# Moving the wait for landed blocks from GpSimd to VectorE, with two reorderings of VectorE's work

### What is the reference?

```python
h = tok(x, quantum_params, post_w, post_b)         # gather, circuit, ev @ post_w.T + post_b
h = h + attn(layernorm(h), W_qkv, b_qkv)           # softmax(q k^T / sqrt(192)) v, per batch of 512
n = layernorm(h)
topk_scores, topk_idx = top_k(n @ Wg, 2)           # 8 experts, 2 per token
p = softmax(topk_scores)
y = gelu(n @ W1[e] + b1[e]) @ W2[e] + b2[e]        # 192 -> 384 -> 192
h = h + sum(p * y[topk_idx])
```

### Which lines change?

GpSimd no longer reads from the table how many blocks must have landed, and no longer waits for them; VectorE reads it and waits, for each block, before weighting it, and adds to a semaphore of its own (`passed_v`). The last stage of the batch loop takes each batch's `shares` ahead of the last maxima, and the last `shares` ahead of the block table. In the second chunk of the circuit the angles' folding is split from their reduction, the last angles, the rotations and the `tails` come ahead of the second batch's maxima, and ScalarE takes `trig(1)` one step later.

```diff
             pool.wait_ge(h2_out, 16 * BATCHES)
-            pool.wait_ge(order_done, 1)
             for m in range(BLOCKS):
-                last_shared = pool.value_load(t_i[0:1, 1, m:m + 1], min_val=1, max_val=BLOCKS + 1)
                 pool.wait_ge(y_done, m + 1)
-                pool.wait_ge(landed, last_shared)
                 hold(pool)
                 pool.indirect_dma_start(
...
+            dve.wait_ge(order_done, 1)
+
             def weighted(m):
+                last_shared = dve.value_load(t_i[0:1, 1, m:m + 1], min_val=1, max_val=BLOCKS + 1)
+                dve.wait_ge(landed, last_shared)
+                dve.sem_inc(passed_v, 1)
                 dve.wait_ge(y_mm, m + 1)
...
             reduce_angles(1)
             row_max(0, 0)
+            fold_angles(1)
             row_max(0, 1)
             spread_max(0)
+            reduce_angles(2)
+            fold_angles(2)
             row_max(1, 0)
-            reduce_angles(2)
-
+
+            rotations(1)
+            ring_tails(1)
             row_max(1, 1)
             spread_max(1)
-            rotations(1)
             chain_start(1)
             row_max(2, 0)
...
                 context_and_root(i - 1)
+                join()
+                root_square()
+                join()
+                slots_and_root(i - 2)
+                normed(i - 2)
+                shares(i - 2)
                 if i + 1 < BATCHES:
                     row_max(i + 1, 1)
-                join()
-                root_square()
-                if i + 1 < BATCHES:
                     spread_max(i + 1)
-                join()
-                slots_and_root(i - 2)
-                normed(i - 2)
-                if i == BATCHES + 1:
-                    block_table()
-                    expert_of(0)
-                    expert_of(1)
-                shares(i - 2)
+
+            block_table()
+            expert_of(0)
+            expert_of(1)
...
                 if i >= -1:
                     spread_w(i + 1)
+                if i == -1:
+                    trig(1)
                 if i == 0:
                     trig(2)
...
                 wt_copy(i + 2)
                 keys_copy(i + 2)
-                if i == -2:
-                    trig(1)
```

More of the change, by code:

```diff
@@ L351, in build @@
         passed = sem("passed")
+        passed_v = sem("passed_v")
         def blocks_of(s):
@@ L762, in cjoin, with angle_parts, reduce_angles @@
                 dve.wait_ge(circuit_step, csteps[0])
-            def reduce_angles(p):
+            def angle_parts(p):
                 c, first, last = angle_tiles(p)
                 theta = theta_all[:, first:last, 0:USED]
-                count, near, fold = [a[:, first - TILE0[c]:last - TILE0[c], 0:USED] for a in (turns, turned, folded)]
-                dve.wait_ge(angles_in[p], 16 * (last - first))
+                own = slice(first - TILE0[c], last - TILE0[c])
+                return (theta, turns[:, own, 0:USED], turned[:, own, 0:USED], folded[:, own, 0:USED], last - first)
+            def reduce_angles(p):
+                theta, count, near, fold, tiles = angle_parts(p)
+                dve.wait_ge(angles_in[p], 16 * tiles)
                 cstep(dve.tensor_scalar(count, theta, 1 / (2 * math.pi), ROUNDER, ALU.mult, ALU.add))
@@ L776, in reduce_angles, with fold_angles @@
                 cstep(dve.scalar_tensor_tensor(theta, count, -TWO_PI_LOW, theta, ALU.mult, ALU.add))
+            def fold_angles(p):
+                theta, count, near, fold, tiles = angle_parts(p)
                 cjoin()
@@ L965, in expectations, with ring_tails @@
                                   ALU.subtract).then_inc(ev_done, 1)
+            def ring_tails(c):
+                n = COUNT[c]
+                r, tl = of(bloch, n), of(tails, n)
+                cjoin()
+                dve.tensor_tensor(tl[:, 0:3:2], r[:, 3:5, 1], r[:, 4:6, 1], ALU.mult)
+                cstep(dve.tensor_copy(tl[:, 3], r[:, 5, 1]))
+                cjoin()
+                dve.tensor_tensor(tl[:, 1], r[:, 3, 1], tl[:, 2], ALU.mult).then_inc(ring_ready, 1)
             def chain_start(c):
@@ L973, in chain_start @@
                 c2 = cos_of(c, 1, 0)
[L974 to L979, removed]
                 dve.tensor_tensor(m[:, :, 0:4], c2[:, 1:5].unsqueeze(2).to_broadcast([P, 4, 4, n]), r[:, 2:6, 0:4],
@@ L1066, in _ @@
             reduce_angles(0)
+            fold_angles(0)
             rotations(0)
@@ L1424, in _ @@
                 context_and_root(i - 1)
-                if i + 1 < BATCHES:
-                    row_max(i + 1, 1)
                 join()
                 root_square()
-                if i + 1 < BATCHES:
-                    spread_max(i + 1)
                 join()
@@ L1433, in _ @@
                 normed(i - 2)
-                if i == BATCHES + 1:
-                    block_table()
-                    expert_of(0)
-                    expert_of(1)
                 shares(i - 2)
+                if i + 1 < BATCHES:
+                    row_max(i + 1, 1)
+                    spread_max(i + 1)
+            block_table()
+            expert_of(0)
+            expert_of(1)
             step(dve.tensor_tensor(seen[:, 0, :], cum[:, c, :], nblk[:, 0, :], ALU.subtract))
```

### What did one profiled run look like?

How to read it: one execution, slowest core, us unless ns; L and a number is a source line. 1 busy time by engine, 2 the same in 40 slices (tenths; PEclk the granted TensorE clock), 3 DMA queues, 4 the chain that set the end, 5 groups by cost and what they waited for, 6 DMA issues and landing times. The chain is left out here.

```text
span 335.8 us, 6220 instructions
## 1 busy us (share of the span) xinstructions
PE 233.3 (69%) x1585; PEld 159.2 (47%) x1585; DVE 176.1 (52%) x698; ACT 95.3 (28%) x223; POOL 251.6 (75%) x283
## 2 busy tenths in 40 slices
PE   0821972667735988788526899999998499989200
PEld 0611631223322444454312777777777287767200
DVE  5748997579978957687797122222321212222100
ACT  1002001355414145653214224323332223224000
POOL 5778979409978787767777578888874888888673
PEclk9999995569757557975555599999999969999855
DMA  6600009900000001111112256565551555555510
GB/s 191 203 14 11 0 24 402 401 12 2 2 0 9 13 12 60 62 62 59 61 60 76 66 62 66 60 69 58 61 61 17 65 59 67 60 67 54 56 10 0
DMA packets 28141, 22.61 MB, mean 67 GB/s; under 512 B 15434, under 2 KB 25546, under 8 KB 27787
## 3 DMA queue, kind: packets, MB, share of 16 engines
q0 software_dynamic: 13296, 7.95, 20.8%
q1 hardware_dynamic: 14524, 14.23, 13.0%
q10 hardware_dynamic: 288, 0.03, 0.1%
HBM read 7.25 MB, written 15.63 MB: 68 GB/s over the span
## 5 line engine op out<-in xcount | busy, mean ns | idle before, releaser
L708 POOL DMA_INDIRECT out<-up x71 | 110.6, 1557 | 31.7 <-issue 12.4
L1972 PE MATMUL bank_b<-down,up 128*128 x426 | 90.2, 351 | 5.2 <-issue 1.5
L1972 PEld LDWEIGHTS bank_b<-down,up 128*128 128x128 f32 x426 | 71.9, 197 | 22.6 <-issue 18.9
L1473 DVE TENSOR_SCALAR up<-bank_b,up 128x192 f32<-128x192 f32 x71 | 29.7, 418 | 99.9 <-PE bank_b L1972 83.3
L659 POOL DMA_INDIRECT routed<-rows,slot x64 | 62.5, 976 | 21.6 <-issue 18.0
L474 POOL DMA_INDIRECT theta_all<-angles,ids x32 | 32.4, 1014 | 10.8 <-issue 9.0
L1651 ACT ACTIVATE up<-bank_a 128x384 f32<-128x384 f32 x71 | 31.3, 496 | 3.3 <-PE bank_a L1962 2.9
L1782 PE MATMUL bank_a<-keys_t,wt 32*128 32x512 f32 x64 | 27.0, 928 | 3.8 <-DVE nmax L1132 2.1
L1775 PE MATMUL bank_b<-queries_t,keys_t 32*128 32x512 f32 x64 | 22.3, 772 | 5.1 <-ACT keys_t L1499 3.6
L1132 DVE TENSOR_REDUCE nmax<-bank_a 128x2 f32<-128x1024 f32 x16 | 19.5, 1219 | 11.1 <-PE bank_a L1782 11.1
L1663 ACT COPY up<-bank_c 128x384 f32<-128x384 f32 x18 | 8.6, 478 | 58.1 <-PE bank_c L1951 58.1
(11 more groups left out here) (420 smaller groups left out, 373.4 us busy)
## 6 DMA issues: line engine op xcount, KB each, us to landing
routed<-pad_rows SPq DMA_DIRECT2D x8, 528.0 KB, 5.5
out<-hres SPq DMA_DIRECT2D x8, 384.0 KB
down<-down_w SPq DMA_DIRECT2D x1, 2304.0 KB, 11.4
up<-up_w SPq DMA_DIRECT2D x1, 1536.0 KB
out<-up POOLq DMA_INDIRECT x71, 3.5
up<-routed SPq DMA_DIRECT2D x69, 16.0 KB, 1.7
routed<-rows,slot POOLq DMA_INDIRECT x64, 2.3
up<-up_w SPq DMA_DIRECT2D x1, 780.0 KB
```

The lines of the kernel that those rows point to most:

```text
L708: pool.indirect_dma_start(out=out_rows, out_offset=bass.IndirectOffsetOnAxis(xb[:, m // STEP % RING, m % STEP, DEST:DEST + 1].bitcast(I32) ...
L1473: dve.tensor_scalar(y[:, m % RESULTS, :], bank_b[:, m % 2, 0:D], xb[:, m // STEP % RING, m % STEP, SHARE:SHARE + 1], None, ALU.mult).then_ ...
L1972: mm = pe.matmul(bank_b[:, m % 2, 0:D], hid[:, m % STEP, c * P:(c + 1) * P], down[:, bass.ds(first + c * D, D)], start=(c == 0), stop=(c = ...
```

### How fast was the old version?

| | before |
|---|---|
| median of 3 runs | 338.84 us (337.96 to 340.34) |
| profiled execution: its own time, span | 337.54 us, 335.8 us |
| busy: GpSimd, TensorE, VectorE, ScalarE | 251.6, 233.3, 176.1, 95.3 us |
| mean granted TensorE clock | 0.803 |
| transfers of the table stage and after: `L659` scatters, `L708` adds | 64, 71 |

### What did the forecast say?

The prediction took the kernel from its first scatter as nearly one GpSimd queue, 1.86 us a block in the last stage. Its +3.5 us there and +1.1 us ahead made +4.6, shaded to +3.6: 342.4 us, 338.0 to 346.5.

### What happened to the run time?

The edit cost 2.1% of the run time.

The changed kernel takes 346.62 us by median (343.65 to 348.58) against 339.23 us before (337.17 to 340.40) measured beside it: a ratio of 1.0214, 95% interval 1.0175 to 1.0253. It is slower by 2.14%, about 7.3 us (7.4 us between the medians).

A forecast was written before the change was run, and what follows sets the result against it.

The forecast's parts named there:

- the work ahead of the last stage: Everything before the last stage's stores: angles and tails earlier, later maxima, later block table; summed to +1.1 us.
- The register load saves nothing: Last stage: taking the load from GpSimd saves almost nothing, since scatters without it also show 0.30 us between them.
- The second chunk comes 2.3 us earlier: Circuit's second chunk: GpSimd starts its strings up to 3 us earlier, VectorE loses a 1.44 us wait; about -2.3 us.
- The last batch's maxima cost 2.1 us: Batch loop: maxima behind the fifth shares run about 3 us later and hold queries with some 1 us slack; +2.1 us.
- The last shares in front of the table cost 1.3 us: Before the block table: shares add 1.1 us and a turn through ScalarE, and first blocks wait for the table; +1.3 us.
- The wait costs 3.5 us in the last stage: Three stalls: weighting and hand-over to GpSimd follow the landing, +0.8 us each, plus 1 to 2 us more; +3.5 us.
- a TensorE that restarts or for dependences two blocks apart: Last stage: TensorE restarting cold after VectorE's lead is drained, or dependences two blocks apart, add +1 to 2 us.
- Shading the sum from +4.6 to +3.6 us: Whole kernel: the summed +4.6 us was lowered to +3.6 us because the VectorE waits may partly hide.

### Why was the prediction wrong: the direction was right, one term had the wrong sign?

The forecast was 342.4 us, 3.6 us over the kernel before; the kernel takes 346.6, 7.3 us more. The main cause of the miss is the work ahead of the last stage, which was put at +1.1 us in all: with its three reorderings alone (the angles, the last batch's maxima, the last shares), and the wait left on GpSimd, the kernel was 1.29% (0.85 to 1.74) slower, about 4.4 us of the 7.3. The rest, about 2.9 us, comes with the wait on VectorE, which was put at +3.5 us; in the trace the stores of the last stage take 2.2 us more for it.

- **The register load saves nothing: right.** The stores keep their pace of 1.86 us with and without it on GpSimd, 0.30 us of it between two stores.
- **The second chunk comes 2.3 us earlier: wrong, and the step that failed.** The forecast moved the last angles, the rotations and the tails ahead of the second batch's row maxima, and counted as gain that GpSimd's strings start up to 3 us earlier and that a wait of 1.44 us of VectorE goes; it did not ask when the last angles land. They land at about 69.2 us; in the trace before, the operation that uses them ran at 69.34 us without a visible wait, since a row maximum stood in front of it. Put ahead of that maximum it holds VectorE for 4.41 us, and the maximum starts at 71.04 instead of 68.17 us. GpSimd's strings are released 1.2 us earlier, but then GpSimd waits 2.02 us for VectorE, and the second chunk's expectations come 0.84 us later (100.19 against 99.35 us). Alone, this reordering made the kernel 0.49% (0.17 to 0.81) slower, about 1.7 us, where the sum had -2.3. That turns the sum from +4.6 to some +8.6 us; the 7.3 measured lies under it because the other terms, the wait on VectorE most of all, had been put somewhat high, which by luck hid part of this error. That the gather, and not another part of this reordering, makes the delay is read from the trace; no run moved the rotations without the last angles.
- **The last batch's maxima cost 2.1 us: right.** Behind the fifth shares they ran at 146.87 instead of 143.46 us, and TensorE's queries at 148.41 instead of 145.47. With VectorE 0.6 us late already, the context behind the queries came 1.9 us later through this (149.42 instead of 146.89 us, less 0.6); over the eight profiles (of the two kernels and of six kernels that hold a part of the change) the three with this reordering are 1.9 to 2.4 us longer from the maxima ahead to this context than the five without. Alone: 0.47% (0.11 to 0.84) slower, about 1.6 us.
- **The last shares in front of the table cost 1.3 us: right in the trace, open by time.** The table is ready 1.1 us later, and in all eight profiles the first store stands 15.3 to 15.4 us behind the table's last operation, so the delay reaches the stores whole. By time the kernel with this alone was 0.34% slower, with an interval (-0.05 to 0.73) that still holds no change.
- **The wait costs 3.5 us in the last stage: mechanism right, size too high in the trace.** Each of the three stalls grew by 0.66 to 0.69 us (0.8 was forecast), and all else in the stage cost 0.2 us, where 1 to 2 were forecast for a TensorE that restarts or for dependences two blocks apart: 2.2 us in all. With the wait put behind the weighting the stalls fell back to 4.35, 3.97 and 4.36 us, those of the kernel before, which shows that the 0.42 us of weighting and its hand-over are what was added behind the landing. The wait alone made the kernel 1.21% (0.68 to 1.73) slower by time, 4.1 us; the lower end of that, 2.3 us, is what the trace shows, and the rest is not told apart from the scatter of TensorE's clock.
- **Shading the sum from +4.6 to +3.6 us because waits might hide: without ground.** No row stood behind it, and it moved the forecast away from the result.

Why there is a stall at all: GpSimd's row of a store is 1.55 us, but the store lands 3.5 us after its issue (median of 71), and a block that must follow the one before it waits for that. The Trainium skill, "Perfetto Trace Analysis", section "DMA Instruction — SWDGE (GPSIMD)", says that the profiler's end of such an instruction is when its descriptors have been generated and not when the data have moved; the 1.55 and 3.5 us here agree.

What stays open: the medians differ by 1.6 us more than the two profiles do. The changed kernel's executions have mean granted clocks of 0.775 to 0.799 against 0.783 to 0.812 before. A lower clock goes with the wait on VectorE: averaged over their executions, the three kernels that have it there (the changed one, the one with the wait alone, the one with the wait behind the weighting) come to 0.782 to 0.789, the five others to 0.793 to 0.798. In the profiles of the same three TensorE idles 18.9 to 19.6 us before the matmuls of the down projection, in the others 5.1 to 5.7 us. Whether the idling lowers the clock, and what time it costs, no run shows.

### What carries over to other kernels?

Before work is moved ahead into an engine's idle time, look up when its input lands, in the first row that uses it and in the transfer that brings it: an operation that never waits behind another may wait for microseconds in front of it, and an engine that works in order holds everything behind it. A wait for order belongs as late as possible, on the signal that hands the finished result over, not in front of work that could be done meanwhile: on VectorE that took the stalls from 5.0, 4.6 and 5.1 us back to 4.35, 3.97 and 4.36. Against the wait left on GpSimd it gained nothing (0.25% slower, not told apart from no change). And a reordering that takes one result earlier should be priced by what it takes later: here the fifth batch's shares came 0.2 us earlier (their last operation at 146.76 against 146.94 us), and the maxima behind them held TensorE 1.9 us longer.

### What did the runs show of the hardware?

TensorE's clock scatters between executions of the same code. The kernel before and the one in which only the wait was moved do the same up to the last stage, yet in the two profiles the first store lies 2.9 us apart (190.99 and 193.84 us). A stretch of both, the kernel before first (stretch in us, its length, then busy time of PE, PEld, DVE, ACT and POOL, then the granted clock, the DMA share and GB/s):

```profile
90.00:110.00 20.00, 10.84 (x72) 6.13 (x73) 16.60 (x71) 6.04 (x12) 17.05 (x26) 0.60 0.02 4
```

```profile
90.00:110.00 20.00, 13.69 (x72) 6.78 (x74) 17.07 (x74) 6.03 (x12) 17.17 (x24) 0.50 0.02 5
```

In the first TensorE had the higher of its two levels, 2.4 GHz, for part of the stretch (0.60 granted), in the second it stayed at the lower, 1.2 GHz, throughout (0.50), and 72 matmuls were busy for 13.69 instead of 10.84 us. At the second chunk's expectations the second profile was still 0.6 us ahead (98.73 against 99.35 us). A single profile of this kernel can therefore place a later event 3 us off, and a part of one per cent is read from several executions.
